# State-space stage: one program in place of rounds, convolution folded into the input projection

## The chip, the cores and the metric

The kernel runs on one core of one Trainium2 chip. The metric is the device time of one execution in microseconds (us). A core has five engines that run their own instruction streams and meet through semaphores: TensorE (PE in the profile), VectorE (DVE), ScalarE (ACT), GpSimd (POOL) and SyncE (SP), which here issues the DMAs.

## What is computed

The program is two layers: a bidirectional state-space block beside attention, then retention beside a mixture of experts. The change touches only the state-space block, for 4 batches of 1024 tokens and 128 channels, in two directions with weights of their own:

```
xz = h @ Win;  x, z = split(xz, 2)                      # 128 -> 128 + 128
x  = silu(sum_k pad(x)[:, k:k+L, :] * Wconv[:, k] + bconv)   # 4 taps, causal
dbc = x @ Wx                                            # 4 + 16 + 16
dt = softplus(dbc[..., :4] @ Wdt + bdt);  Bm, Cm = dbc[..., 4:20], dbc[..., 20:]
hc = exp(dt * A[n]) * hc + dt * Bm[n] * x               # over time, for each of 16 states n
y  = sum_n hc[n] * Cm[n]
y  = (y + Dp * x) * silu(z);  out = y @ Wout
```

## The kernel before

Channels lie on the 128 partitions and time runs along the free axis, so a tile is 128x1024 in fp32. A "round" here is one batch in one direction: 16 steps, one for each state n. There are 8 rounds, q = 0 to 7 (q = 2b + direction).

One step k of the scan goes over five engines. PE spreads the row of B over the partitions into `m_bb` (`spread_b`, L1010); ACT makes the decay `m_da` (`decay`, L1060); DVE multiplies `m_bb` by `m_dtx` in PSUM (L1089) and runs the scan into `m_hs` (L1094); POOL multiplies by the row of C, which SP has fetched into `m_crow`, into `m_hc` (L1113); PE adds that into `m_y` with an identity product (`sum_y`, L1026). `m_hs`, `m_hc` and `m_bb` have two buffers each, `m_da` and `m_crow` four. Hence scan k waits for `m_hc` of step k-2, `m_hc` k waits for `sum_y` of k-2, and `spread_b` k waits for scan k-2. Engines run their instructions in the order of the program, so each wait holds what stands behind it.

While one round is scanned, the next is prepared: `prepare_pe`, `prepare_ac`, `prepare_ve` and `prepare_sp` slot pieces of it behind chosen steps n. They are the two input projections into the single PSUM tile `m_z`, the convolution (one multiply and three multiply-adds on DVE, L923 and L927), the small products, the three bf16 parts of B (`m_bparts`, with the residue `m_bres`, L934 and L937), softplus (L943, L945 and L948 on DVE, an exp and a log on ACT) and dt times x (`m_dtx`, L950, DVE).

The order of the work is written out by hand. A block (`scan_round`) holds the two rounds of one batch. It runs three times in a loop and once more written out. Each block ends with both gates done, the output product, the copy, the addition of the input, a barrier of all engines and the clearing of the semaphores. Ahead of the blocks stand one that loads the weights and one that prepares the first round. The attention phase follows.

Of the kernel before, what the change touches and what calls it, by code (L numbers as in the profile page):

```python
# [771 lines left out]

def phase_mamba(nc, d, keep):
# [8 lines left out]
    PARTS = 3 * 32
    rows = d["bc_rows"]
    with ExitStack() as ctx:
        sb = lambda n, s, t=fp32: ctx.enter_context(nc.sbuf_tensor(n, s, t))
# [29 lines left out]
        halves = [slice(h * HALF, (h + 1) * HALF) for h in range(2)]

        with nc.Block() as block:
            @block.sync
            def _(sp):
                n = 0  # L820
                for i in range(2):
                    q = f"m{i + 1}_"
                    col = lambda a: a.rearrange("(c o) -> c o", o=1)
                    for dst, src in ((w_in[:, i, :], d[q + "Win"]), (w_x[:, i, :], d[q + "Wx"]),
                                     (w_dt[:, i, :], d[q + "Wdt"]), (w_out[:, i, :], d[q + "Wout"]),
                                     (w_conv[:, i, :], d[q + "Wconv"]), (a_log[:, i, :], d[q + "Alog"]),
                                     (vec[:, i, 0:1], col(d[q + "bconv"])), (vec[:, i, 1:2], col(d[q + "bdt"])),
                                     (vec[:, i, 2:3], col(d[q + "Dp"]))):
                        sp.dma_start(dst, src).then_inc(S["load"], 16)
                        n += 16  # L830
                sp.dma_start(pick[:, :, :], d["pick"]).then_inc(S["load"], 16)
                sp.wait_ge(S["load"], n + 16)

            @block.scalar
            def _(ac):
                ac.wait_ge(S["load"], 16 * 19)
                ac.activation(a_neg[:, :, :], a_log[:, :, :], ACT.Exp).then_inc(S["expA"], 1)

            @block.vector
            def _(ve):  # L840
                ve.wait_ge(S["expA"], 1)
                ve.tensor_scalar(a_neg[:, :, :], a_neg[:, :, :], -1.0, None, ALU.mult).then_inc(S["a"], 1)
                ve.memset(x_pad[:, 0:W], 0.0).then_inc(S["pad"], 1)
                ve.memset(x_pad[:, L + W:L + 2 * W], 0.0).then_inc(S["pad"], 1)
# [8 lines left out]
        def prepare_pe(pe, j, b, q, n):  # L853
# [4 lines left out]
            h_b = lambda h: K["h_T"][:, bass.ds(b * L + h * HALF, HALF)]  # L858
            xs_j = lambda h: xs[:, j, halves[h]]
            if n == 0:  # L860
                if q:
                    pe.wait_ge(S["dtz"], q)
                project(z, w_in[:, j, 0:DI], h_b, "xmm")
            elif n == 2:
                pe.wait_ge(S["xcp"], q + 1)
                project(z, w_in[:, j, DI:2 * DI], h_b, "zmm")
            elif n == 7:
                pe.wait_ge(S["zcp"], q + 1)
                pe.wait_ge(S["xs"], q + 1)
                project(z[0:DR + 2 * DS, :], w_x[:, j, :], xs_j, "dbcmm")  # L870
            elif n == 9:
                pe.wait_ge(S["dbccp"], q + 1)
                project(z[0:PARTS, :], w_b[:, j, :], xs_j, "bmm")
            elif n == 11:
                pe.wait_ge(S["bres"], q + 1)
                project(z, w_dt[:, j, :], lambda h: dbc[0:DR, halves[h]], "dtmm")

        def prepare_ac(ac, j, q, n):
            rev = slice(None) if j == 0 else slice(None, None, -1)
            if n == 1:  # L880
# [1128 lines left out]
```

## Time and profile before

| | us |
|---|---|
| median of 3 runs | 2868.59 (2867.59 to 2874.52) |
| profiled execution | 2863.7 |
| its span, first to last instruction | 2861.9 |
| state-space stage: loads of its weights begin | 163.3 |
| first multiply of the scan (L1089) | 215.0 |
| last scan ends | 828.2 |
| addition of the input in the last block (L1103) ends | 840.3 |

Times within the trace are microseconds from the start of the span. A row of the timeline gives start, duration, engine, line, operation and tiles, with how long the engine sat idle before it and what released it. PE shows a matmul of fp32 operands as two records.

### The profile page before, as it was taken

What the parts mean: (1) busy time and instruction counts of PE and PEld (TensorE: products, weight loads), DVE (VectorE), ACT (ScalarE), POOL (GpSimd) and SP (SyncE); (2) the same over time, 40 slices, a digit from 0 to 9 for tenths busy, and PEclk for the clock granted to TensorE, in tenths of its full rate; (3) what the DMA queues carried; (4) which work ended last, traced back from release to release, by engine and by line L of the source; (5) the groups of instructions that cost most, each with busy time, mean ns of one, the idle gap of its engine ahead of it and who ended that gap; (6) DMA issues with size and microseconds to landing.
All of it is one profiled execution on the core that took longest, in us unless ns stands there. A gap on an engine that the chain in (4) does not pass through costs nothing. (4 is left out here: it accounts for less than half of the span.)

```text
span 2861.9 us, 38263 instructions
## 1 busy us (share of the span) xinstructions
PE 2210.2 (77%) x13573; PEld 1057.6 (37%) x13604; DVE 1912.6 (67%) x2366; ACT 1498.8 (52%) x2184; POOL 803.1 (28%) x645
## 2 busy tenths in 40 slices
PE   3417767676743699999999993499998688869998
PEld 2302222222210122222222221256665466656666
DVE  3529979898966488888888851677665499961111
ACT  2424344343410477777777773254545499973333
POOL 2205545454560000000000000334232288870000
PEclk8658989787885799999999997599999899989999
DMA  2314233232323112121111002000000300000000
GB/s 86 132 36 141 98 118 114 90 117 90 112 74 96 38 43 76 39 63 52 52 63 50 21 2 73 0 2 2 1 2 1 74 1 1 1 1 5 8 8 11
DMA packets 70962, 142.69 MB, mean 50 GB/s; under 512 B 28384, under 2 KB 37384, under 8 KB 67208
## 3 DMA queue, kind: packets, MB, share of 16 engines
q1 hardware_dynamic: 70792, 140.45, 15.0%
q8 instruction: 103, 1.69, 0.2%
q14 instruction: 67, 0.55, 0.1%
HBM read 121.99 MB, written 17.99 MB: 49 GB/s over the span
## 5 line engine op out<-in xcount | busy, mean ns | idle before, releaser
L678 ACT ACTIVATE b_probs<-b_score 128x512 f32<-128x512 f32 x1056 | 556.5, 602 | 328.8 <-PE b_score L617 314.8
L708 DVE TENSOR_REDUCE b_mpart<-b_small 128x2 f32<-128x1024 f32 x512 | 603.6, 1222 | 185.0 <-PE b_small L593 183.7
L1113 POOL TENSOR_TENSOR m_hc<-m_hs,m_crow 128x1024 f32<-128x1024 f32 x128 | 323.4, 2529 | 351.5 <-DVE m_hs L1094 162.1
L617 PE MATMUL b_score<-b_q,b_k 77*128 77x512 bf16 x1024 | 320.6, 388 | 38.9 <-DMA b_qx<-b_mparts 35.0
L1026 PE MATMUL m_y<-m_hc,ident 128*128 128x512 f32 x512 | 283.1, 682 | 31.5 <-POOL m_hc L1113 26.9
L1094 DVE TENSOR_TENSOR_SCAN m_hs<-m_da,m_bb 128x1024 f32<-128x1024 f32 x128 | 292.7, 2287 | 15.9 <-POOL m_hc L1113 11.6
L593 PE MATMUL b_small<-b_km,b_qm 50*128 50x512 bf16 x1024 | 209.0, 405 | 56.5 <-DMA b_qm<-q_mask 37.5
L1010 PE MATMUL m_bb<-m_bparts,m_pick 96*128 96x512 bf16 x256 | 88.9, 437 | 145.4 <-DVE m_hs L1094 120.0
L1060 ACT ACTIVATE m_da<-m_dt,m_aneg 128x1024 f32<-128x1024 f32 x128 | 141.1, 1141 | 103.4 <-DVE m_hs L1094 89.9
L593 PEld LDWEIGHTS b_small<-b_km,b_qm 50*128 50x128 bf16 x1024 | 49.2, 93 | 361.1 <-issue 245.8
L1688 PE MATMUL e_l<-phi,xn_T 128*128 128x256 f32 x512 | 130.0, 398 | 60.8 <-DVE e_e L1727 47.9
L757 POOL CAST b_mparts<-b_mrow 33x128 bf16<-33x128 f32 x16 | 4.5, 281 | 609.5 <-DVE b_mrow L720 609.5
L1867 ACT ACTIVATE f_exT<-f_l 128x512 f32<-128x512 f32 x128 | 76.0, 597 | 188.5 <-PE f_l L1843 120.2
L1026 PEld LDWEIGHTS m_y<-m_hc,ident 128*128 128x128 f32 x512 | 107.2, 216 | 161.0 <-issue 95.4
L1089 DVE TENSOR_TENSOR m_bb<-m_dtx,m_bb 128x1024 f32<-128x1024 f32 x128 | 155.3, 1213 | 12.3 <-PE m_bb L1010 12.3
L1853 PEld LDWEIGHTS f_a<-f_y,f_exT 128*128 128x128 f32 x1024 | 133.4, 191 | 50.7 <-issue 46.3
L617 PEld LDWEIGHTS b_score<-b_q,b_k 77*128 77x128 bf16 x1024 | 78.3, 97 | 194.7 <-issue 68.0
L1853 PE MATMUL f_a<-f_y,f_exT 128*128 128x129 f32 x1024 | 135.1, 275 | 5.6 <-DVE f_o L1912 4.0
L637 PE MATMUL b_acc<-b_probs,b_v 128*32 128x512 f32 x1024 | 138.1, 612 | 0.0
L637 PE MATMUL b_acc<-b_probs,xn_T 128*32 128x512 f32 x1024 | 136.4, 605 | 0.0
L1842 PE MATMUL f_l<-xn_T,phi 128*128 128x512 f32 x256 | 133.6, 604 | 0.2 <-issue 0.2
L1700 PE MATMUL e_g<-e_w,mo_T 128*128 128x256 f32 x512 | 124.5, 387 | 8.6 <-DVE e_w L1712 5.1
(281 smaller groups left out, 3618.6 us busy)
## 6 DMA issues: line engine op xcount, KB each, us to landing
m_crow<-bc_rows SPq DMA_DIRECT2D x128, 512.0 KB, 3.6
b_k<-k_parts SPq DMA_DIRECT2D x48, 192.0 KB
b_q<-q_parts SPq DMA_DIRECT2D x144, 64.0 KB
v_tiles<-a_vb SPq DMA_DIRECT2D x4, 2048.0 KB, 6.4
b_v<-v_tiles SPq DMA_DIRECT2D x2, 2048.0 KB, 8.2
xn_T<-v_tiles SPq DMA_DIRECT2D x2, 2048.0 KB, 8.2
q_parts<-a_spq SPq DMA_DIRECT2D x4, 768.0 KB, 3.9
k_parts<-a_spk SPq DMA_DIRECT2D x4, 768.0 KB, 5.4
```

The source lines that it names most:

```text
L593: mm = pe.matmul(out[:, i * HALF:(i + 1) * HALF], qm[G % 2][64 * i:64 * i + MK, pair, t * P:(t + 1) * P], km[G % 2][64 * i:64 * i + MK, pa ...
L617: mm = pe.matmul(out[:, :], kb[g][0:ROWS, j, t * P:(t + 1) * P], qb[g][0:ROWS, j, h * HALF:(h + 1) * HALF], start=True, stop=True)
L637: mm = pe.matmul(acc[32 * j:32 * j + 32, :], v_b[b % 2][:, n % 8, AG * g + j, :], probs[:, m % 8, :], start=(n % 8 == 0), stop=(n % 8 == 7))
L678: ac.activation(probs[:, m % 8, :], score[m % 3][:, :], ACT.Exp).then_inc(S["score_read"], 1)
L708: ve.tensor_reduce(mpart[:, s2, i:i + NT + 1:NT, h], src[:, :].rearrange("p (i n) -> p i n", i=2), AX.X, ALU.max).then_inc(S["small_read"], 1)
L1026: mm = pe.matmul(y[:, halves[h]], K["ident"][:, :], hc[:, k % 2, halves[h]], start=(k % DS == 0), stop=(k % DS == DS - 1))
L1060: ac.activation(da[:, k % RING, :], dt[:, i, :], ACT.Exp, scale=a_neg[:, i, n:n + 1]).then_inc(S["da"], 1)
L1089: ve.tensor_tensor(bb[k % 2][:, :], dtx[:, i, :], bb[k % 2][:, :], ALU.mult).then_inc(S["dbx"], 1)
L1094: ve.tensor_tensor_scan(hs[:, k % 2, :], da[:, k % RING, :], bb[k % 2][:, :], 0.0, ALU.mult, ALU.add)\
L1113: nc.gpsimd.tensor_tensor(hc[:, k % 2, :], hs[:, k % 2, :], c_row[:, k % RING, :], ALU.mult)\
L1842: pe.matmul(logit[q % 3][:, :], K["phi"][:, i * P:(i + 1) * P], K["xn_T"][:, at:at + HALF], start=True, stop=False)
L1853: mm = pe.matmul(acc[t][:, :], exT[:, r % RING, t * P:(t + 1) * P], y[:, u // 2 % 2, i, :], start=(i == 0), stop=(i == ST - 1))
```

## The change

The state-space stage becomes one block without loop or inner barrier.

- `load_mamba` allocates the weights earlier, and their 19 DMAs are issued by SP at the end of its list in the very first block (`phase_prepare`). Wconv is now fetched as a row broadcast to all partitions.
- Before the first round POOL makes eight 128x128 matrices `m_wtap`, the x half of Win times one tap of Wconv. The convolution is then four accumulated matmuls for each half of the tile, on shifted columns of `h_T` (in `prepare_pe`, n == 5). The four DVE operations and the padded copy go.
- The residue `m_bres`, the low part of B, dt times x, the multiplication by silu(z) and the addition of the input move from DVE to POOL. ACT copies B's product out of PSUM for that, and makes dt before softplus and its absolute value with two activations (Identity, Abs).
- The output product is written to `m_z`, and the scan goes on while the last sums of the round before, its gate and its output product are finished: the gate on DVE stands behind step n = 1 and on POOL likewise, the product on PE at n = 3, the copy on ACT at n = 4, the addition on POOL at n = 5.

The core of the diff:

```diff
+            if n == 5:
+                if q:
+                    pe.wait_ge(S["dabs"], q)
+                if q >= 2:
+                    pe.wait_ge(S["ocp"], q - 1)
...
+                for h in range(2):
+                    for s in range(DC):
...
+                        mm = pe.matmul(z[:, lo:hi], w_tap[:, j, DC - 1 - s, :], K["h_T"][:, at + lo + by:at + hi + by],
+                                       start=(s == 0), stop=(s == DC - 1), skip_group_check=True)
+                mm.then_inc(S["xmm"], 1)
+            elif n == 6:
+                pe.wait_ge(S["xs"], q + 1)
+                project(z, w_in[:, j, DI:2 * DI], lambda h: K["h_T"][:, at + h * HALF:at + (h + 1) * HALF], "zmm")
...
+            if n == 12:
+                ve.wait_ge(S["dtz"], q + 1)
+                ve.wait_ge(S["dln"], q + 1)
+                ve.scalar_tensor_tensor(dt[:, j, :], dt[:, j, :], 0.0, dtx[:, j, :], ALU.max, ALU.add).then_inc(S["dt"], 1)
...
+            if n == 10:
+                po.wait_ge(S["bf"], q + 1)
+                po.wait_ge(S["bhi"], q + 1)
+                nc.gpsimd.tensor_tensor(b_res[:, :], b_res[:, :], b_parts[:, j, :], ALU.subtract).then_inc(S["bres"], 1)
+            elif n == 12:
+                po.wait_ge(S["bmid"], 2 * (q + 1))
...
+                nc.gpsimd.tensor_tensor(b_parts[64:96, j, :], b_res[64:96, :], b_parts[64:96, j, :], ALU.subtract).then_inc(S["blo"], 1)
+                po.wait_ge(S["blo"], q + 1)
+                po.wait_ge(S["dt"], q + 1)
+                po.wait_ge(S["xs"], q + 1)
+                nc.gpsimd.tensor_tensor(dtx[:, j, :], dt[:, j, :], xs[:, j, :], ALU.mult).then_inc(S["dtx"], 1)
...
+                for k in range(ROUND):
+                    q, n = k // DS, k % DS
+                    if k + 2 < ROUND:
+                        spread_b(k + 2)
+                    if n == 3 and q:
+                        project_out(q - 1)
+                    if q + 1 < Q:
+                        prepare_pe(pe, q + 1, n)
+                    if n == 2 and q:
+                        sum_y(k - 2)
+                    if k and not (n == 1 and q):
+                        sum_y(k - 1)
...
-        with nc.Fori(0, B - 1) as b:
-            scan_round(b, last=False)
-        scan_round(B - 1, last=True)
```

On PE the pieces of the preparation stand at other places of a round. Before, from step n = 8 of a block's first round on (`m_wx`, `m_wb` and `m_wdt` are the small products):

```order
L1010 MATMUL m_bb<-m_bparts,m_pick 128x512 x2
L1026 MATMUL m_y<-m_hc,ident 128x512 x2
L1010 MATMUL m_bb<-m_bparts,m_pick 128x512 x2
L856 MATMUL m_z<-m_xs,m_wb 96x512 x2
L1026 MATMUL m_y<-m_hc,ident 128x512 x2
L1010 MATMUL m_bb<-m_bparts,m_pick 128x512 x2
L1026 MATMUL m_y<-m_hc,ident 128x512 x2
L1010 MATMUL m_bb<-m_bparts,m_pick 128x512 x2
L856 MATMUL m_z<-m_dbc,m_wdt 128x512 x2
L1026 MATMUL m_y<-m_hc,ident 128x512 x2
```

A free step lies between two pieces. Now, from step n = 5 of the second round to n = 8:

```order
L967 MATMUL m_bb<-m_bparts,m_pick 128x512 x2
L850 MATMUL m_z<-h_T,m_wtap 128x512
L850 MATMUL m_z<-h_T,m_wtap 128x511
L850 MATMUL m_z<-h_T,m_wtap 128x510
L850 MATMUL m_z<-h_T,m_wtap 128x509
L850 MATMUL m_z<-h_T,m_wtap 128x512 x4
L987 MATMUL m_y<-m_hc,ident 128x512 x2
L967 MATMUL m_bb<-m_bparts,m_pick 128x512 x2
L832 MATMUL m_z<-h_T,m_win 128x512 x2
L987 MATMUL m_y<-m_hc,ident 128x512 x2
L967 MATMUL m_bb<-m_bparts,m_pick 128x512 x2
L832 MATMUL m_z<-m_xs,m_wx 36x512 x2
```

The eight convolution matmuls stand between a spread and the sum of the step before it, and five steps in a row now carry a piece.

On POOL there was nothing between the products with C. Before, the looped block and the written-out one, 32 steps each (L94 are barriers and the clearing of semaphores):

```order
L1113 TENSOR_TENSOR m_hc<-m_hs,m_crow 128x1024 x32
L983 UNCONDITIONAL_BRANCH
L94 ISA x8
L1117 REGISTER_ALU
L1117 COMPARE_AND_BRANCH
L1106 UNCONDITIONAL_BRANCH
L1113 TENSOR_TENSOR m_hc<-m_hs,m_crow 128x1024 x32
```

Now, from step 3 of the third round to step 1 of the fourth:

```order
L1105 TENSOR_TENSOR m_hc<-m_hs,m_crow 128x1024 x4
L1091 TENSOR_TENSOR mo_T<-m_ob,xn_T 128x1024
L1105 TENSOR_TENSOR m_hc<-m_hs,m_crow 128x1024 x5
L921 TENSOR_TENSOR m_bres<-m_bres,m_bparts 96x1024
L1105 TENSOR_TENSOR m_hc<-m_hs,m_crow 128x1024 x2
L926 TENSOR_TENSOR m_bparts<-m_bres,m_bparts 32x1024
L930 TENSOR_TENSOR m_dtx<-m_dt,m_xs 128x1024
L1105 TENSOR_TENSOR m_hc<-m_hs,m_crow 128x1024 x5
```

The branches and barriers are gone, and five kinds of side operation (the gate's product stands behind the last row shown) are in line with `m_hc`, two of them in one place.

## Rows read from the trace of the kernel before

**Rows 1.** Window: stretch, length, then PE, PEld, DVE, ACT, POOL busy, PEclk, DMA, GB/s

```profile
213.00:841.00 628.00, 445.68 (x940) 159.10 (x940) 558.98 (x346) 249.66 (x228) 323.43 (x128) 0.85 0.31 109
```

**Rows 2.** Groups by line, 190 to 835 us: busy, mean ns; idle before, releaser

```profile
L1113 POOL TENSOR_TENSOR m_hc<-m_hs,m_crow 128x1024 f32<-128x1024 f32 x128 | 323.4, 2529 | 351.5 <-DVE m_hs L1094 162.1 <-PE m_y L1026 120.9 <-issue 68.1
L1094 DVE TENSOR_TENSOR_SCAN m_hs<-m_da,m_bb 128x1024 f32<-128x1024 f32 x128 | 292.7, 2287 | 15.9 <-POOL m_hc L1113 11.6
L1089 DVE TENSOR_TENSOR m_bb<-m_dtx,m_bb 128x1024 f32<-128x1024 f32 x128 | 155.3, 1213 | 12.3 <-PE m_bb L1010 12.3
L1060 ACT ACTIVATE m_da<-m_dt,m_aneg 128x1024 f32<-128x1024 f32 x128 | 141.1, 1141 | 103.4 <-DVE m_hs L1094 89.9 <-DVE m_dt L948 13.2
...
L927 DVE SCALAR_TENSOR_TENSOR m_conv<-m_xpad,m_wconv,m_conv 128x1024 f32<-128x1024 f32 x21 | 26.7, 1270 | 0.0
L950 DVE TENSOR_TENSOR m_dtx<-m_dt,m_xs 128x1024 f32<-128x1024 f32 x8 | 24.0, 3002 | 0.3
...
L1079 DVE SCALAR_TENSOR_TENSOR m_gated<-m_xs,m_vec,m_y 128x1024 f32<-128x1024 f32 x8 | 10.1, 1268 | 23.4 <-PE m_y L1026 23.4
...
L890 ACT ACT_TABLE_LOAD x7 | 9.0, 1283 | 33.1 <-DVE m_conv L927 33.1
```

**Rows 3.** Timeline of steps without side work, last round

```profile
815.57 2.29 DVE L1094 TENSOR_TENSOR_SCAN m_hs<-m_da,m_bb 128x1024 f32<-128x1024 f32 x1
...
817.77 1.21 DVE L1089 TENSOR_TENSOR m_bb<-m_dtx,m_bb 128x1024 f32<-128x1024 f32 x1
...
817.93 2.35 POOL L1113 TENSOR_TENSOR m_hc<-m_hs,m_crow 128x1024 f32<-128x1024 f32 x1 [1.09 <-DVE m_hs L1094]
...
819.01 2.29 DVE L1094 TENSOR_TENSOR_SCAN m_hs<-m_da,m_bb 128x1024 f32<-128x1024 f32 x1
```

**Rows 4.** Timeline of PE work back to back, first round

```profile
233.20 1.88 PE L1026 MATMUL m_y<-m_hc,ident 128*128 128x512 f32 x4
...
234.91 0.60 PE L1010 MATMUL m_bb<-m_bparts,m_pick 96*128 96x512 bf16 x2
...
235.35 1.88 PE L1026 MATMUL m_y<-m_hc,ident 128*128 128x512 f32 x4
```

**Rows 5.** Timeline, a POOL and a DVE product that overlap

```profile
279.52 3.26 POOL L1113 TENSOR_TENSOR m_hc<-m_hs,m_crow 128x1024 f32<-128x1024 f32 x1 [1.09 <-DVE m_hs L1094]
...
280.59 3.27 DVE L950 TENSOR_TENSOR m_dtx<-m_dt,m_xs 128x1024 f32<-128x1024 f32 x1
```

**Rows 6.** Timeline at block boundaries: last scan, first multiplies of blocks 2, 4

```profile
357.62 2.29 DVE L1094 TENSOR_TENSOR_SCAN m_hs<-m_da,m_bb 128x1024 f32<-128x1024 f32 x1
...
377.62 1.23 DVE L1089 TENSOR_TENSOR m_bb<-m_dtx,m_bb 128x1024 f32<-128x1024 f32 x1 [3.16 <-PE m_bb L1010]
...
697.01 1.23 DVE L1089 TENSOR_TENSOR m_bb<-m_dtx,m_bb 128x1024 f32<-128x1024 f32 x1 [2.96 <-PE m_bb L1010]
```

**Rows 7.** Timeline, start of the stage

```profile
163.29 0.37 SPq L829 DMA_DIRECT2D m_win<-in_L_attn_m_Win_dram  x1
...
178.25 3.40 PE L856 MATMUL m_z<-h_T,m_win 128*128 128x512 f32 x4 [21.10 <-PEq L95]
...
215.00 1.23 DVE L1089 TENSOR_TENSOR m_bb<-m_dtx,m_bb 128x1024 f32<-128x1024 f32 x1 [3.03 <-PE m_bb L1010]
```

**Rows 8.** Timeline, end of the stage

```profile
825.90 2.29 DVE L1094 TENSOR_TENSOR_SCAN m_hs<-m_da,m_bb 128x1024 f32<-128x1024 f32 x1
...
839.02 1.23 DVE L1103 TENSOR_TENSOR mo_T<-m_ob,xn_T 128x1024 f32<-128x1024 f32 x1 [3.71 <-ACT m_ob L1052]
```

**Rows 9.** Windows of 2 us around a gap of PE (columns as in rows 1)

```profile
285.00:287.00 2.00, 0.00 (x0) 0.00 (x0) 1.97 (x2) 0.00 (x0) 0.00 (x0) 0.99 0.19 64
287.00:289.00 2.00, 1.62 (x3) 0.80 (x4) 1.97 (x3) 1.15 (x1) 1.60 (x1) 0.50 0.00 0
...
291.00:293.00 2.00, 2.00 (x7) 1.05 (x6) 1.97 (x2) 0.00 (x0) 1.66 (x1) 1.00 0.66 238
```

**Rows 10.** Timeline, SP's issue of the weights: its last one

```profile
171.68 0.46 SPq L831 DMA_DIRECT2D m_pick<-in_pick_dram  x1
```

More of the change, by code:

```diff
@@ L819, in _ @@
             def _(sp):
[L820 to L830, printed above, removed]
@@ new lines, in _ @@
+                for n in range(DS):
+                    prepare_ac(ac, 0, n)
+                ac.wait_ge(S["a"], 1)
+                decay(0)
+                decay(1)
+                for k in range(ROUND):
+                    q, n = k // DS, k % DS
+                    if k + 2 < ROUND:
+                        decay(k + 2)
+                    if n == 4 and q:
+                        copy_out(q - 1)
+                    if q + 1 < Q:
+                        prepare_ac(ac, q + 1, n)
+                copy_out(Q - 1)
@@ L845, in _ @@
+                ve.wait_ge(M["in"], 16 * len(M["loads"]))
                 ve.memset(w_b[:, :, :], 0.0).then_inc(S["wb"], 1)
@@ L848, in _ @@
                     ve.tensor_copy(w_b[:, :, 32 * a:32 * a + DS], w_x[:, :, DR:DR + DS]).then_inc(S["wb"], 1)
-        S.clear()
-        def prepare_pe(pe, j, b, q, n):
-            def project(out, lhsT, rhs, sig):
-                for h in range(2):
-                    mm = pe.matmul(out[:, halves[h]], lhsT, rhs(h), start=True, stop=True)
-                mm.then_inc(S[sig], 1)
[L858 to L876, printed above, removed]
@@ new lines, in _, with gate, add_input @@
+                gate(Q - 1)
+            @block.gpsimd
+            def _(po):
+                def gate(q):
+                    po.wait_ge(S["y1"], q + 1)
+                    nc.gpsimd.tensor_tensor(gated[:, :], gated[:, :], zs[:, q % 2, :], ALU.mult).then_inc(S["y2"], 1)
+                def add_input(b):
+                    po.wait_ge(S["ocp"], 2 * b + 2)
+                    at = slice(b * L, (b + 1) * L)
+                    nc.gpsimd.tensor_tensor(K["mo_T"][:, at], ob[:, :], K["xn_T"][:, at], ALU.add).then_inc(S["mo"], 1)
+                po.wait_ge(M["in"], 16 * len(M["loads"]))
+                for j in range(2):
+                    for s in range(DC):
+                        nc.gpsimd.tensor_tensor(w_tap[:, j, s, :], w_in[:, j, 0:DI], M["w_row"][:, j, :, s], ALU.mult).then_inc(S["wtap"], 1)
+                for n in range(DS):
+                    prepare_po(po, 0, n)
+                for k in range(ROUND):
+                    q, n = k // DS, k % DS
+                    po.wait_ge(S["h"], k + 1)
+                    po.wait_ge(S[f"c{k % RING}"], 16 * (k // RING + 1))
+                    if k >= 2:
+                        po.wait_ge(S["ysum"], k - 1)
+                    nc.gpsimd.tensor_tensor(hc[:, k % 2, :], hs[:, k % 2, :], c_row[:, k % RING, :], ALU.mult).then_inc(S["hc"], 1)
+                    if n == 1 and q:
+                        gate(q - 1)
+                    if n == 5 and q and q % 2 == 0:
+                        add_input(q // 2 - 1)
+                    if q + 1 < Q:
+                        prepare_po(po, q + 1, n)
+                gate(Q - 1)
+                add_input(B - 1)
```

429 lines of the change are left out of this document (194 added, 235 removed).

## Prediction

> **What bounds the kernel now.** I read the stage's window first: of 628 us DVE is busy for 559, PE for 446, POOL for 323, ACT for 250 [rows 1]. The idle columns of the groups confirm it: DVE hardly waits in front of its scans (15.9 us in 128) or multiplies (12.3), while POOL and ACT wait mostly for the scan [rows 2]. So DVE sets the pace inside a round. A step without side work takes 819.01 - 815.57 = 3.44 us from scan to scan: the scan's 2.29 and the multiply's 1.21, slightly overlapped [rows 3].
>
> The second cost is the block boundary. The last scan of the first block ends at 357.62 + 2.29 = 359.91 and the next block's first multiply starts at 377.62: 17.7 us with no scan [rows 6]. There are three of these.
>
> From first multiply to first multiply the looped blocks average (697.01 - 215.00) / 3 = 160.7 us, 80.3 a round [rows 6, 7]. The last block runs from 697.01 to the end of the last scan, 825.90 + 2.29 = 828.2: 131.2 us [rows 6, 8]. It is written out without a loop and prepares one round, not two; 131.2 + 17.7 is 11.8 short of 160.7, about one preparation's work on DVE. So I give long straight-line code no price of its own.
>
> **The change, part by part.** *What leaves DVE.* Three conversions of the convolution at 1.27, dt times x at 3.00 (3.27 when it meets a POOL product, [rows 2, 5]) and smaller ones. What stays in a round is 16 steps of 3.44, one softplus step of about 1.2 (the shape of the multiply) and one gate of 1.27: 57.5 us [rows 2, 3]. If DVE never waited, a round would be 57.5.
>
> *What PE gets.* Back to back, a sum takes 234.91 - 233.20 = 1.71 us of PE and a spread 235.35 - 234.91 = 0.44; their results come about 0.17 later [rows 4]. A step is 2.15, within 3.44. An fp32 product over both halves is 1.71. The convolution is eight products where a sum is two, so 4 x 1.71 = 6.83. A round then costs PE 16 x 2.15 + 6.83 + 4 x 1.71 (z, the two small ones, dt) + 1.71 (output) = 49.8 us at this clock. That is under 57.5 in the mean, but n = 5 to 9 hold 5 x 2.15 + 6.83 + 4 x 1.71 = 24.4 us of it against 17.2 of DVE's steps. PE is behind there, and with two buffers of each tile DVE can't run ahead.
>
> *What POOL gets.* The product is 2.35 us undisturbed [rows 3]. The residue, the low part, dt times x and the gate are of that kind, one each a round, the addition every second: 4.5 x 2.35 = 10.6. With 16 x 2.35 = 37.6 POOL has 48.2 us, also below 57.5 in the mean; but each side product stands ahead of an `m_hc`.
>
> *A round step by step.* I take t = 0 at the end of scan 2 and follow the queues with these durations; ACT's 1024-column operations are put at 1.0 to 1.15 and its table loads at 1.28 [rows 2]. PE was kept from sum 0 until now: sums 0 and 1 run to 4.0, so `m_hc` 2 ends at 4.9 and scan 4 at 7.3 (0.4 late). The output product runs 4.4 to 6.1. Scan 5 ends at 10.7, spread 7 follows, and the convolution runs 11.2 to 18.1. Behind it wait sum 4 (to 19.8), then `m_hc` 6 (20.1 to 22.45; it needs sum 4's result), then scan 8, which ends at 24.8 where 21.0 was due: 3.8 lost. Now each step of PE carries a projection, 3.86 us: sum 5 ends at 24.3, sum 6 at 28.1, sum 7 at 32.0, sum 8 at 36.2. DVE follows through `m_hc` (sum k-2, product k, scan k+2): scan 9 ends at 29.3, scan 10 at 33.1, scan 11 at 37.0, scan 12 at 41.2. From 8 to 12 that is 16.4 for 13.8, and 6.4 lost in all since scan 5. The absolute value leaves ACT at 36.8, exp and log with a decay and a table load between end at 41.35, so the softplus step finds its input as scan 12 ends and scan 13 ends at 46.2. On POOL the residue holds `m_hc` 11 to 43.6, `m_hc` 12 ends at 45.95, the low part at 48.3, dt times x at 50.7 and `m_hc` 13 at 53.05. So scan 15 starts at 53.1, 2.3 after its multiply: it ends at 55.4. Scans 16, 17, the gate and scan 18 follow at 58.8, 62.3, 63.5 and 67.0. A round is 67.0 us: 57.5 and 9.5 of waits, made by PE from 5 to 12 and by POOL at 15.
>
> *The clock.* In this walk PE has nothing to do from 62.8 to 67.1. In the trace a gap of this size (no PE work from 283 to 287) is followed by granted clock 0.50, the 1.2 GHz level, and by 1.00 some 4 us of work later [rows 9]. If it falls there, both sums take double until about t = 4: `m_hc` 2 starts at 4.7, not 2.6, and scan 4 is 2.2 late. A smaller gap (2.9, ahead of sum 13) may do it again where PE has slack. I add 3.0 and take 70.0 us; without falls 67.0, and twice the price 73.
>
> *Start and end.* The block that loads weights and waits goes, but the 19 DMAs are issued in the first block: 163.29 to 172.14, 8.85 us [rows 7, 10], of which I put 3.5 on the path, since SP would have waited there for `gdir` anyway (nothing at best, 8.85 at worst). The first projection then starts after the taps, at about 165.6 instead of 178.25. The first convolution, half of it at 1.2 GHz (4 x 0.85 by [rows 7]), takes 8.5; from there the chain (x, z, two small products, dt, exp, log, then the parts of B and dt times x on POOL) comes to the first multiply at 203.0, with the 3.5 at 206.5 against 215.00: 8.5 saved. At the end the gate's second half and the addition run on POOL, 2.35 for 1.23 each: 2.3 lost.
>
> *Sum.* First multiply 206.5; scan 2 of the first round ends 10.4 later, 216.9; seven periods of 70.0 bring 706.9; from scan 2 to scan 15 of the last round, which prepares nothing, 13 x 3.44 = 44.7 and 0.5 for the late start: 752.1 against 828.2. That is 76.1 saved, less 2.3: 73.8. The profiled execution was 2863.7, so 2789.9. It lies 4.9 under the median of 2868.59; in terms of medians I say 2795.
>
> The bounds: periods of 67.0 give 21 less, 2774. Periods of 73 and the whole issue time give 21 + 5 more, 2821. If POOL's side products take 3.3 us where they meet DVE's [rows 5], at most 4.5 x 0.95 = 4.3 a round, 30 more: 2825, and 2851 with both terms before.
>
> **A rule that speaks against the change.** A 1024-column product of two SBUF tiles is 1.23 us on DVE (L1103) and 2.35 on POOL [rows 3, 8]. The Trainium skill, GPSIMD Engine Reference, section 4.1 Engine selection, says to keep elementwise multiplies and adds on VectorE, GpSimd being about twice as slow for two inputs. The trace agrees, 1.9 times. By the rule alone the move would lose 1.12 us each time; by the rows it wins as long as POOL's 48 us stay under DVE's 57.5.
>
> **Rivals.**
> *POOL sets the pace.* In the trace `m_hc` takes 3.26 where it met dt times x on DVE, and that took 3.27 [rows 5]. After the change both kinds run on POOL, one behind the other; DVE keeps one product of two SBUF tiles (softplus), so I expect about one long product a round. But `m_hc` averages 2.53 over the stage [rows 2], and POOL also waits for ACT's parts of B and for softplus at n = 12. If the wait there grows by 6 us, `m_hc` 13 does too, and nothing takes it up: a round of 76, seven times 6 more, 2837. Chance 0.25, taken with any other way in which rounds come to 73 to 79.
> *PE at the lower clock.* PE's 49.8 us hold at 2.4 GHz; at 1.2 GHz a round needs 99.6. The stage's mean was 0.85 [rows 1], with stretches at 0.50. The rounds become longer than the 80.3 of now when the mean falls below 49.8 / 80.3 = 0.62 of full clock; with 0.50 throughout, seven rounds of 99.6 give 2795 + 207 = 3002, slower. Against it: PE is busier now, and steady steps ran at 1.00. Chance 0.05.
> *Nothing gained.* What DVE no longer does comes back as waits in full: rounds at 80 with the boundary gone into them, 2865. Chance 0.03.
> *More gained.* Another order of PE and POOL events than I walked, with fewer waits: rounds of 65 or less, 2760 and down to 2707 at 57.5. Chance 0.09.
> The forecast, rounds from 66 to 73, has 0.58.
>
> **How the numbers follow.** Predicted is the forecast's 2795. The range 2768 to 2838 leaves out the slow half of what is above 76 us a round, the lower clock, and rounds below 66. A measurement of this kernel tells about 0.3% (9 us) from no change: the forecast, the rival POOL and the larger gain are faster, and 0.93 with the tail of the second; within 0.3% 0.02; slower 0.05.
>
> **What would show it.** Right: no pause of DVE between batches; scan-to-scan of 3.44 at n = 3, 4 and 6, an interval near 7 from scan 7 to scan 8, four near 4 behind it, and one near 5.7 from scan 14 to scan 15, with `m_hc` as releaser; DVE in the scan stage about 57.5 busy of 70 a round; `m_hc` near 2.4. Wrong: a granted clock under 0.7 in the stage; POOL busy without gaps; a first multiply later than 215; a later start of every phase in front of the stage by more than 9 us; waits of DVE for `m_da`, which would put ACT's table loads on the path.

## The result, and the profile after

The changed kernel takes 2802.61 us (median of 4, 2800.24 to 2806.72) against 2868.28 us: ratio 0.9775, 95% interval 0.9762 to 0.9788. That is 65.7 us faster where 73.6 were forecast, inside the range of 2768 to 2838. The profiled execution took 2804.8 us, its span is 2803.0.

The head of the page of the changed kernel, busy us and share of the span by engine, and the window from the first multiply to the last scan (columns as in [rows 1]):

```profile
span 2803.0 us, 38116 instructions
PE 2211.9 (79%) x13669; PEld 1068.3 (38%) x13700; DVE 1827.8 (65%) x2280; ACT 1516.5 (54%) x2200; POOL 869.0 (31%) x689
```

```profile
213.00:763.00 550.00, 440.80 (x1010) 167.58 (x1011) 483.47 (x270) 259.77 (x237) 371.83 (x158) 0.91 0.35 120
```

The scan stage takes 550 us where it took 613 from first multiply to last scan. DVE is busy 88% of it where it was 91% (555 us of 613 from the first multiply to the end of the last scan), with 72 us less work; PE's 441 us are now 80% of it, not 72%, and its mean clock is 0.91, not 0.85. Nothing is near full: waits hold several engines in turn. The groups of the same stage (columns as in [rows 2]):

```profile
L1105 POOL TENSOR_TENSOR m_hc<-m_hs,m_crow 128x1024 f32<-128x1024 f32 x128 | 300.2, 2351 | 176.8 <-PE m_y L987 143.0 <-DVE m_hs L1074 33.7
L1074 DVE TENSOR_TENSOR_SCAN m_hs<-m_da,m_bb 128x1024 f32<-128x1024 f32 x128 | 292.7, 2287 | 44.5 <-POOL m_hc L1105 41.5
...
L1069 DVE TENSOR_TENSOR m_bb<-m_dtx,m_bb 128x1024 f32<-128x1024 f32 x128 | 154.9, 1210 | 27.5 <-PE m_bb L967 21.9 <-POOL m_dtx L930 5.5
...
L913 DVE SCALAR_TENSOR_TENSOR m_dt<-m_dt,m_dtx 128x1024 f32<-128x1024 f32 x8 | 39.4, 4919 | 38.1 <-ACT m_dtx L901 38.1
...
L926 POOL TENSOR_TENSOR m_bparts<-m_bres,m_bparts 32x1024 bf16<-32x1024 f32 x8 | 22.6, 2823 | 10.9 <-ACT m_bparts L904 9.9
```

Two readings stand against [rows 2]. The product with C waited mostly for the scan (162 us) and now waits for the sums on PE (143 us): PE has become the engine that is waited for. And the one softplus step left on DVE (L913), 1.20 us before at this shape, takes 4.9 in the mean.

The start of the stage in the timeline, then its end:

```profile
166.50 1.28 ACT L1029 ACT_TABLE_LOAD   x1 [20.36 <-PEq L95]
...
173.74 3.83 POOL L1096 TENSOR_TENSOR m_wtap<-m_win,m_wrow 128x128 f32<-128x128 f32 x8 [15.22 <-issue]
175.82 9.28 PE L850 MATMUL m_z<-h_T,m_wtap 128*128 128x512 f32 x16 [15.85 <-POOL m_wtap L1096]
```

```profile
213.11 1.23 DVE L1069 TENSOR_TENSOR m_bb<-m_dtx,m_bb 128x1024 f32<-128x1024 f32 x1 [5.55 <-POOL m_dtx L930]
...
760.78 2.29 DVE L1074 TENSOR_TENSOR_SCAN m_hs<-m_da,m_bb 128x1024 f32<-128x1024 f32 x1
...
775.76 2.34 POOL L1091 TENSOR_TENSOR mo_T<-m_ob,xn_T 128x1024 f32<-128x1024 f32 x1 [4.50 <-ACT m_ob L1018]
```

The block is open at 166.5, yet POOL's first tap product starts at 173.7, released by nothing in the program.

One round of the changed kernel, in pieces. First from gate to gate, 428.03 - 357.29 = 70.7 us; the six distances between the seven gates inside the stage have a mean of 70.8 (five are 70.0 to 70.7, one is 72.5):

```profile
357.29 1.26 DVE L1053 SCALAR_TENSOR_TENSOR m_gated<-m_xs,m_vec,m_y 128x1024 f32<-128x1024 f32 x1
...
428.03 1.25 DVE L1053 SCALAR_TENSOR_TENSOR m_gated<-m_xs,m_vec,m_y 128x1024 f32<-128x1024 f32 x1
```

Its steps 2 to 8, in the timeline:

```profile
362.06 1.03 PE L967 MATMUL m_bb<-m_bparts,m_pick 96*128 96x512 bf16 x2 [4.03 <-DVE m_hs L1074]
362.89 6.12 PE L987 MATMUL m_y<-m_hc,ident 128*128 128x512 f32 x8
...
366.68 2.34 POOL L1105 TENSOR_TENSOR m_hc<-m_hs,m_crow 128x1024 f32<-128x1024 f32 x1 [4.58 <-PE m_y L987]
...
369.16 2.29 DVE L1074 TENSOR_TENSOR_SCAN m_hs<-m_da,m_bb 128x1024 f32<-128x1024 f32 x1 [2.58 <-POOL m_hc L1105]
...
375.64 7.02 PE L850 MATMUL m_z<-h_T,m_wtap 128*128 128x512 f32 x16
...
384.55 2.35 POOL L1105 TENSOR_TENSOR m_hc<-m_hs,m_crow 128x1024 f32<-128x1024 f32 x1 [4.18 <-PE m_y L987]
...
387.03 2.29 DVE L1074 TENSOR_TENSOR_SCAN m_hs<-m_da,m_bb 128x1024 f32<-128x1024 f32 x1 [0.95 <-POOL m_hc L1105]
```

and its clock, in windows of 6 us:

```profile
362.00:368.00 6.00, 5.94 (x9) 2.50 (x10) 4.54 (x4) 1.15 (x1) 1.42 (x2) 0.50 0.07 29
368.00:374.00 6.00, 6.00 (x17) 2.17 (x16) 4.81 (x3) 2.64 (x3) 3.98 (x3) 1.00 0.50 162
```

PE stands idle for 4.0 us and comes back at 1.2 GHz (0.50). The two sums take 6.12 us together, where back to back at full clock they would take 3.6, and most of that falls on the first: the product behind it starts at 366.68, 3.8 us after the sum began. Scan 4 waits 2.58 us for that product. Then the convolution holds sum 4, sum 4 holds product 6, and that holds scan 8. The steps 12 to 15 of the same round:

```profile
405.15 4.64 POOL L1105 TENSOR_TENSOR m_hc<-m_hs,m_crow 128x1024 f32<-128x1024 f32 x2
...
405.42 5.45 DVE L913 SCALAR_TENSOR_TENSOR m_dt<-m_dt,m_dtx 128x1024 f32<-128x1024 f32 x1
...
409.93 2.92 POOL L926 TENSOR_TENSOR m_bparts<-m_bres,m_bparts 32x1024 bf16<-32x1024 f32 x1
...
412.05 2.29 DVE L1074 TENSOR_TENSOR_SCAN m_hs<-m_da,m_bb 128x1024 f32<-128x1024 f32 x1
412.93 2.35 POOL L930 TENSOR_TENSOR m_dtx<-m_dt,m_xs 128x1024 f32<-128x1024 f32 x1
...
415.24 2.34 POOL L1105 TENSOR_TENSOR m_hc<-m_hs,m_crow 128x1024 f32<-128x1024 f32 x1
...
418.94 2.29 DVE L1074 TENSOR_TENSOR_SCAN m_hs<-m_da,m_bb 128x1024 f32<-128x1024 f32 x1
```

The softplus step begins while POOL makes products 11 and 12 and ends 1.1 us after them. Scan 15 (418.94) finds product 13 done (417.58) and doesn't wait.

The long step has a second effect, on PE. In the timeline of the same round:

```profile
414.39 1.03 PE L967 MATMUL m_bb<-m_bparts,m_pick 96*128 96x512 bf16 x2 [4.87 <-DVE m_hs L1074]
415.22 3.62 PE L987 MATMUL m_y<-m_hc,ident 128*128 128x512 f32 x4
```

PE stands idle for 4.9 us behind the step and comes back at the lower clock again: the sum takes 3.62 us instead of 1.88. No scan waits for it: the intervals there are 3.44 and 3.45.

### The profile page after: what moved, and what is told of

Its sections match the earlier page's. It is cut to its first block and busy times, and to the rows that moved or that the text cites. A ratio compares the mean times of both kernels' runs of the same rounds, so it can differ in the third digit from the quotient of the medians.

```text
span 2803.0 us, 38116 instructions
## 1 busy us (share of the span) xinstructions
PE 2211.9 (79%) x13669; PEld 1068.3 (38%) x13700; DVE 1827.8 (65%) x2280; ACT 1516.5 (54%) x2200; POOL 869.0 (31%) x689
## 5 line engine op out<-in xcount | busy, mean ns | idle before, releaser
L1105 POOL TENSOR_TENSOR m_hc<-m_hs,m_crow 128x1024 f32<-128x1024 f32 x128 | 300.2, 2351 | 176.8 <-PE m_y L987 143.0
L1074 DVE TENSOR_TENSOR_SCAN m_hs<-m_da,m_bb 128x1024 f32<-128x1024 f32 x128 | 292.7, 2287 | 44.5 <-POOL m_hc L1105 41.5
L987 PE MATMUL m_y<-m_hc,ident 128*128 128x512 f32 x512 | 276.4, 670 | 12.6 <-POOL m_hc L1105 12.5
L595 PE MATMUL b_small<-b_km,b_qm 50*128 50x512 bf16 x1024 | 208.5, 405 | 57.5 <-DMA b_qm<-q_mask 38.5
L1683 PEld LDWEIGHTS e_l<-phi,xn_T 128*128 128x128 f32 x512 | 93.9, 193 | 97.9 <-DVE e_e L1722 72.8
```

The lines of the kernel that those rows point to most:

```text
L595: mm = pe.matmul(out[:, i * HALF:(i + 1) * HALF], qm[G % 2][64 * i:64 * i + MK, pair, t * P:(t + 1) * P], km[G % 2][64 * i:64 * i + MK, pa ...
L987: mm = pe.matmul(y[:, halves[h]], K["ident"][:, :], hc[:, k % 2, halves[h]], start=(k % DS == 0), stop=(k % DS == DS - 1))
L1074: ve.tensor_tensor_scan(hs[:, k % 2, :], da[:, k % RING, :], bb[k % 2][:, :], 0.0, ALU.mult, ALU.add)\
L1105: nc.gpsimd.tensor_tensor(hc[:, k % 2, :], hs[:, k % 2, :], c_row[:, k % RING, :], ALU.mult).then_inc(S["hc"], 1)
L1683: mm = pe.matmul(logit[s % 2][:, b, :], K["xn_T"][:, b * L + t * P:b * L + (t + 1) * P], K["phi"][:, c * CW:(c + 1) * CW], start=True, sto ...
```

## The experiments

Each kernel is the changed one with one edit, unless it says otherwise. "First multiply" and "last scan" are positions in the trace; a round is the mean distance between the seven gates. The ratios are against the kernel before, timed beside each.

| kernel | us | ratio (95%) | first multiply | round | last scan ends |
|---|---|---|---|---|---|
| changed kernel | 2802.6 | 0.9775 (0.9762 to 0.9788) | 213.1 | 70.8 | 763.1 |
| e1_prime | 2794.4 | 0.9754 (0.9722 to 0.9786) | 206.8 | 70.6 | 757.3 |
| e2_side_on_dve | 2822.9 | 0.9853 (0.9821 to 0.9885) | 211.1 | 74.3 | 786.5 |
| e3_sum_early | 2785.1 | 0.9719 (0.9688 to 0.9751) | 213.8 | 68.2 | 746.4 |
| e4_relu_psum | 2785.5 | 0.9716 (0.9688 to 0.9743) | 214.8 | 68.2 | 747.3 |
| e5_taps_dve | 2794.5 | one run | 207.0 | 70.7 | 757.8 |
| e6_conv_split | 2794.1 | one run | 213.2 | 70.0 | 757.6 |
| e7_conv_on_dve | 2807.3 | 0.9789 (0.9769 to 0.9809) | 206.4 | 72.4 | 768.3 |
| e8_join | 2762.4 | 0.9626 (0.9607 to 0.9644) | 207.5 | 66.2 | 724.7 |
| e9_dtx_later | 2751.3 | one run | 207.2 | 65.0 | 717.0 |
| e10_spread_out | 2744.4 | 0.9574 (0.9558 to 0.9590) | 207.5 | 64.2 | 710.5 |

Totals scatter by a few us from run to run; positions inside the stage do not, and the verdicts rest on them.

**The wait at the start.** e1_prime:

```diff
                 po.partition_all_reduce(mmr[:, :], mm[:, :], P, bass.bass_isa.ReduceOp.max).then_inc(S["all"], 1)
+                po.wait_ge(S["all"], 1)
+                nc.gpsimd.tensor_tensor(prime[:, :], K["reg_tok"][:, 0:8], K["reg_tok"][:, 0:8], ALU.mult).then_inc(S["prime"], 1)
```

> One tiny GpSimd product (128x8) is put right behind the all-reduce of the phase before the state-space stage; nothing else differs from the changed kernel. Theory A: the first ordinary GpSimd product after an all-reduce waits some 7 us that belong to nothing in the program (the tap products started at 173.7 us where the block stood open at 166.5). Then the tiny product takes that wait, most of it under the end of the phase: tap products start at about 167, the first multiply of the scan at 206 to 207 instead of 213.1, and the total falls by 6 to 7 us. Theory B: the wait belongs to the place (the weights' DMAs, or the start of the new block): the first multiply stays at 213 and nothing changes.

POOL in its timeline:

```profile
158.93 0.37 POOL L409 PARTITION_ALL_REDUCE c_mmr<-c_mm  x1 [24.31 <-issue]
...
166.05 0.19 POOL L411 TENSOR_TENSOR c_prime<-reg_tok 128x8 f32<-128x8 f32 x1 [6.75 <-issue]
...
167.43 3.87 POOL L1099 TENSOR_TENSOR m_wtap<-m_win,m_wrow 128x128 f32<-128x128 f32 x8 [1.19 <-POOLq L95]
```

The 0.19 us product takes a wait of 6.75 us, the taps start as the block opens, and the first multiply stands at 206.8: theory A. e5_taps_dve made the taps on DVE:

```diff
+                for j in range(2):
+                    for s in range(DC):
+                        ve.tensor_tensor(w_tap[:, j, s, :], w_in[:, j, 0:DI], M["w_row"][:, j, :, s], ALU.mult).then_inc(S["wtap"], 1)
                 ve.memset(w_b[:, :, :], 0.0).then_inc(S["wb"], 1)
```

> The eight tap products (128x128) are made by VectorE, which stands idle there, instead of GpSimd; the rest is the changed kernel. The tiny product behind the all-reduce had already moved the first multiply from 213.1 to 206.8 us. Theory A (GpSimd's wait follows the all-reduce and is over by itself while ACT and PE prepare the first round): the convolution starts at about 168 instead of 175.8, the first multiply stands at 205 to 206, and GpSimd's first product, the residue, shows no wait of its own. Theory B (GpSimd pays those 7 us only when its first product comes): the residue starts some 7 us after its inputs and the first multiply stays above 210.

```profile
188.94 1.01 ACT L889 ACTIVATE m_bres<-m_z 96x1024 f32<-96x1024 f32 x1
...
190.10 2.12 POOL L921 TENSOR_TENSOR m_bres<-m_bres,m_bparts 96x1024 f32<-96x1024 f32 x1 [31.57 <-ACT m_bres L889]
```

In its timeline POOL's first product, the residue, starts 0.15 us behind its input: theory A, though the first multiply stands at 207.0, 1 us above its span. The wait is over by then. But the time since the all-reduce is not what ends it. The kernel before, in its timeline:

```profile
155.33 0.37 POOL L406 PARTITION_ALL_REDUCE c_mmr<-c_mm  x1 [24.86 <-issue]
...
216.30 2.29 DVE L1094 TENSOR_TENSOR_SCAN m_hs<-m_da,m_bb 128x1024 f32<-128x1024 f32 x1
...
223.78 4.65 POOL L1113 TENSOR_TENSOR m_hc<-m_hs,m_crow 128x1024 f32<-128x1024 f32 x2 [68.08 <-issue]
```

Its first product with C stands 68 us behind the all-reduce and still starts 5.2 us after scan 0. The row of C was there (issued at 213.74, landed 4.6 us later), and the first products of the three later blocks start within 0.1 us of their scan. Counted from the opening of the block that holds POOL's first product, the start comes after 7.2 us in the changed kernel and 10.0 in the kernel before. What starts the wait is open: no run leaves the all-reduce out.

**The side operations.** e2_side_on_dve:

```diff
-                nc.gpsimd.tensor_tensor(b_res[:, :], b_res[:, :], b_parts[:, j, :], ALU.subtract).then_inc(S["bres"], 1)
+                ve.tensor_tensor(b_res[:, :], b_res[:, :], b_parts[:, j, :], ALU.subtract).then_inc(S["bres"], 1)
...
-                    nc.gpsimd.tensor_tensor(gated[:, :], gated[:, :], zs[:, q % 2, :], ALU.mult).then_inc(S["y2"], 1)
+                    ve.tensor_tensor(gated[:, :], gated[:, :], zs[:, i, :], ALU.mult).then_inc(S["y2"], 1)
```

(and likewise the low part, dt times x and the addition)

> The residue, the low part of B, dt times x, the gate's second product and the addition of the input go back from GpSimd to VectorE, at the same steps; the rest is the changed kernel. Theory A (VectorE sets the pace of a round, and what is taken from it is gained): VectorE gets 4.5 x 1.22 = 5.5 us more a round, and some of it stretched where it meets a GpSimd product, while the waits for PE stay: rounds of about 76 instead of 70.5 us, total up by about 35 to 40 us less 3 at the start and 2 at the end. Theory B (GpSimd is twice as slow and its queue holds the products that the scan waits for, so the move gained nothing): rounds of 70.5 or less, total equal or lower.

The groups of its stage:

```profile
L915 DVE TENSOR_TENSOR m_bparts<-m_bres,m_bparts 32x1024 bf16<-32x1024 f32 x8 | 24.0, 3003 | 1.1 <-ACT m_bparts L904 0.9
L922 DVE TENSOR_TENSOR m_bres<-m_bres,m_bparts 96x1024 f32<-96x1024 f32 x8 | 19.5, 2433 | 28.0 <-ACT m_bres L889 28.0
...
L913 DVE SCALAR_TENSOR_TENSOR m_dt<-m_dt,m_dtx 128x1024 f32<-128x1024 f32 x8 | 9.7, 1215 | 8.4 <-ACT m_dtx L901 8.4
```

Rounds of 74.3, not 76: theory A, with a smaller size. DVE gets 9.5 us (3.0, 2.4, 2.2, 1.2 and half of 1.4 by its groups), and 4.2 come back because the softplus step is at 1.2 again. The reason is in its timeline:

```profile
411.96 1.20 DVE L913 SCALAR_TENSOR_TENSOR m_dt<-m_dt,m_dtx 128x1024 f32<-128x1024 f32 x1
412.12 3.24 POOL L1096 TENSOR_TENSOR m_hc<-m_hs,m_crow 128x1024 f32<-128x1024 f32 x1 [1.09 <-DVE m_hs L1073]
413.19 3.26 DVE L915 TENSOR_TENSOR m_bparts<-m_bres,m_bparts 32x1024 bf16<-32x1024 f32 x1
```

POOL works beside the step here too, but begins 0.16 us after it; in the changed kernel POOL began 0.27 us before it. By the intervals between scans the gate's product adds 2.3 us to a round and the residue 2.1, a wait of scan 12 falls by 0.8, and the interval of step 12, with the low part and dt times x in it, grows by only 0.3. The move to POOL was worth 3.5 us a round; total 20 us.

**The convolution.** e7_conv_on_dve (its core):

```diff
+            if n == 6:
+                ve.wait_ge(S["xcp"], q + 1)
...
+                ve.tensor_scalar(conv[:, :], tap(0), M["w_conv"][:, j, 0:1], None, ALU.mult).then_inc(S["cv"], 1)
+                for k in range(1, DC):
+                    ve.wait_ge(S["cv"], DC * q + k)
+                    ve.scalar_tensor_tensor(conv[:, :], tap(k), M["w_conv"][:, j, k:k + 1], conv[:, :], ALU.mult, ALU.add)\
+                      .then_inc(S["cv"], 1)
```

> The convolution is undone alone: one input projection for x at n = 5, a copy by ACT, one multiply and three multiply-adds on VectorE in one piece behind step 6, and everything behind the second projection one step later. Theory A (VectorE sets the pace, PE holds it back only at 5 to 12): VectorE gets 4.6 us a round, PE loses 5.1 and with them most of the 6.4 us of waits: rounds of 68 to 71, so the convolution on PE alone brought nothing. Theory B (work taken from VectorE is gained in full): rounds of 75 or more, total up by 30 us.

The groups of its stage:

```profile
L912 DVE SCALAR_TENSOR_TENSOR m_conv<-m_xpad,m_wconv,m_conv 128x1024 f32<-128x1024 f32 x21 | 41.5, 1978 | 0.7
...
L909 DVE TENSOR_SCALAR m_conv<-m_xpad,m_wconv 128x1024 f32<-128x1024 f32 x7 | 9.0, 1280 | 0.8 <-ACT m_xpad L863 0.7
```

72.4: between the two, near A. The four operations cost DVE 7.2 us, not 4.6, since here they lie beside POOL's products. With 7.2 us more on DVE the round is only 1.6 longer: the rest is PE's time coming free: the interval from scan 7 to scan 8 is back at 3.44. Most of what the convolution on PE takes from DVE it costs again. Without the taps on POOL the first multiply also comes at 206.4, so the last scan ends only 5.2 us later than in the changed kernel.

**What size has the piece?** e6_conv_split:

```diff
-            if n == 5:
+            if n in (4, 5):
...
-                for h in range(2):
+                for h in (n - 4,):
...
-                mm.then_inc(S["xmm"], 1)
+                if n == 5:
+                    mm.then_inc(S["xmm"], 1)
```

> The convolution's eight matmuls stand in two pieces, one half of the tile at n = 4 and one at n = 5; the rest is the changed kernel. Theory A: PE is behind from step 2 on (both sums there, a lower clock, then the output product at n = 3), so it has no free time before the convolution and works without a pause either way: the piece's size doesn't matter, scan 8 comes at the same time, rounds of 70.0 to 70.5. Theory B: the single piece of 6.8 us is what holds sum 4 and with it scan 8, and two pieces of 3.4 fit into the slack of two steps: rounds of 67 to 69.

PE in its timeline:

```profile
371.05 3.60 PE L850 MATMUL m_z<-h_T,m_wtap 128*128 128x512 f32 x8
374.48 1.88 PE L988 MATMUL m_y<-m_hc,ident 128*128 128x512 f32 x4
376.20 0.60 PE L968 MATMUL m_bb<-m_bparts,m_pick 96*128 96x512 bf16 x2
...
376.63 3.59 PE L850 MATMUL m_z<-h_T,m_wtap 128*128 128x512 f32 x8
```

70.0, theory A: PE works without a pause either way, as the starts show (371.05, 374.48, 376.20, 376.63). From the second round on, the intervals of steps 6 and 7 together are 10.2 to 10.8 us, where they were 10.7 to 11.2.

**The late sum and the clock.** e3_sum_early:

```diff
-                    if n == 2 and q:
-                        sum_y(k - 2)
-                    if k and not (n == 1 and q):
+                    if k:
                         sum_y(k - 1)
```

> The first sum of a round stands at step n = 1 behind its spread (it waits there for the gate) instead of at n = 2; nothing else differs. Theory A: PE then has no gap of 4 us ahead of step 2, its clock stays at full there, scan 4 is not late: a round of 67.5 to 68.2 instead of 70.5 us, total down by 16 to 21 us, mean granted clock of the scan stage above 0.91. Theory B: the 2.6 us are given back further on, at the softplus step or at GpSimd's side products, whose inputs come from ACT and not through the scan: rounds stay within 0.5 of 70.5.

Its first sum of a round, from the timeline, and the window from step 2 on:

```profile
356.77 1.98 PE L987 MATMUL m_y<-m_hc,ident 128*128 128x512 f32 x4 [0.56 <-DVE m_gated L1051]
```

```profile
360.00:366.00 6.00, 4.65 (x12) 1.45 (x12) 5.93 (x5) 1.15 (x1) 4.91 (x3) 1.00 0.34 119
```

Theory A in each point: the sum waits 0.56 us for the gate, the clock stays at 1.00 where it was 0.50, scan 4 follows 3.44 behind scan 3, and five of six rounds are 67.9 or 68.0. Nothing was given back. The edit both removes the gap and moves a sum out of step 2, so it doesn't part the clock's share from the order's.

**The long softplus step.** e4_relu_psum:

```diff
-                ac.activation(dt[:, j, :], z[:, :], ACT.Identity, bias=vec[:, j, 1:2]).then_inc(S["dtz"], 1)
                 ac.activation(dtx[:, j, :], z[:, :], ACT.Abs, bias=vec[:, j, 1:2]).then_inc(S["dabs"], 1)
+                ac.activation(z[:, :], z[:, :], ACT.Relu, bias=vec[:, j, 1:2]).then_inc(S["dtz"], 1)
...
-                ve.scalar_tensor_tensor(dt[:, j, :], dt[:, j, :], 0.0, dtx[:, j, :], ALU.max, ALU.add).then_inc(S["dt"], 1)
+                ve.tensor_tensor(dt[:, j, :], dtx[:, j, :], z[:, :], ALU.add).then_inc(S["dt"], 1)
```

PE's two waits for `dabs` become waits for `dt`; they are not shown.

> ACT makes relu(dt) in place in PSUM (instead of dt in SBUF), and VectorE's softplus step adds the logarithm to it: one operand in PSUM and one in SBUF in place of two in SBUF. The output product and the next projections wait until it is done. Theory A: the 5.45 us of that step come from its two SBUF operands while GpSimd multiplies; it falls to 1.2 to 1.3 us. GpSimd's own chain at n = 12 (product 12, low part, dt times x, product 13) was hidden behind it and takes its place: scan 15 now waits for product 13, rounds of 68.8 to 69.3, total down by 9 to 12 us. Theory B: the whole 4.2 us were on the path: rounds of 66.3, total down by 29. Theory C: the length has another cause, and the step stays above 5 us.

The groups of its stage:

```profile
L1074 DVE TENSOR_TENSOR_SCAN m_hs<-m_da,m_bb 128x1024 f32<-128x1024 f32 x128 | 292.7, 2287 | 59.1 <-POOL m_hc L1105 56.4
...
L913 DVE TENSOR_TENSOR m_dt<-m_dtx,m_z 128x1024 f32<-128x1024 f32 x8 | 9.6, 1198 | 38.4 <-ACT m_dtx L901 38.4
```

The step is 1.20 us: two SBUF operands beside POOL's products made it 5.45. The edit also changes the operation, from one with a scalar to a plain add, but that is not it: in e2 the old form took 1.20, and a plain TENSOR_TENSOR with two SBUF operands took 3.26. The interval from scan 12 to scan 13 falls from 8.83 to 4.57, and the one from scan 14 to scan 15 grows from 3.44 to 5.71, where the scan now waits for product 13 (56.4 us of waits for POOL in the stage, 41.5 before). Net 2.0 a round by these two; the other 0.6 are an interval of step 3 of 5.4 to 5.8 instead of 6.0, and the one long round of the changed kernel (72.5), which is missing here. The mean round is 68.2, 0.6 below A's span and 1.9 above B's: theory A's mechanism, with 0.6 us more gained than it said.

**Joined.** e8_join has the edits of e3, e4, e5 and e6:

> Taps on VectorE, the first sum at n = 1, the convolution in two pieces, relu in PSUM, all together. Theory A (the terms add: 2.5 for the sum, 2.2 for the softplus step, about 1 for the two pieces now that PE has slack before them, 7 to 8 at the start): first multiply at 205 to 206, rounds of 64.5 to 65.5, total about 2756 us against 2802.6 of the changed kernel. Theory B (behind the first limits stands one common one, GpSimd's chain at n = 12 with ACT's exp and log ahead of it): rounds stay at 67 or above, total 2770 or more.

2762.4 us: rounds of 66.2, 0.7 above A's span and below B's 67. The sum came whole, the start with 5.6 us of 7 to 8, the two pieces with about half of their 1 us; the wait of 2.3 us ahead of scan 15 is still there, in its timeline:

```profile
400.71 2.29 DVE L1076 TENSOR_TENSOR_SCAN m_hs<-m_da,m_bb 128x1024 f32<-128x1024 f32 x1 [2.29 <-POOL m_hc L1104]
```

e9_dtx_later moves dt times x behind product 13:

```diff
                 po.wait_ge(S["blo"], q + 1)
+            elif n == 13:
                 po.wait_ge(S["dt"], q + 1)
```

> The joined kernel of before with one edit: GpSimd makes dt times x one step later (n = 13), so the low part and this product no longer stand together ahead of product 13. Theory A (two side products in one place cost what one at a time does not: product 13 is 3.6 us late where about 2.2 are hidden): the interval from scan 14 to scan 15 falls from 5.71 to under 4 us, rounds of 63.9 to 64.5 instead of 66.2, total down by some 13 us. Theory B (the product is then late itself for the next round's first multiply, and the time comes back there): rounds of 66 or more.

The interval to scan 15 is 3.45, theory A; but 1.1 us of the 2.3 come back at once as a wait of the next round's first multiply, B's mechanism, and the round is 65.0, above A's 64.5 and below B's 66. e10_spread_out adds:

```diff
-            if n in (4, 5):
+            if n in (3, 4):
...
-                    if n == 3 and q:
+                    if n == 2 and q:
                         project_out(q - 1)
```

(and the copy at n = 3)

> The kernel with dt times x at n = 13 and, besides, the output product at n = 2 and its copy at n = 3, the convolution's halves at n = 3 and 4, so that step 5 carries nothing on PE. Theory A (what is left of a round over 57.5 us is PE falling behind from one piece after another; a free step gives 1.3 us back): rounds of 61.5 to 63.5 us, total 2730 to 2742. Theory B (the softplus step waits for ACT and the earlier start shows nowhere, or the output product now waits for the gate and holds the sums): rounds no shorter than without this edit, 64 or more.

64.2 us a round against 65.0, and 2744.4 in all: 0.8 gained where A's 61.5 to 63.5 asked for 1.5 to 3.5, and B's threshold of 64 is where it landed; the waits moved to steps 5 to 7 and only partly went. It beats both kernels: 4.3% under the one before and 2.1% under the changed one (0.9574 / 0.9775 = 0.979).

## Why the prediction was right

The 14.9 us between the forecast 2789.9 and the 2804.8 of the profiled execution come apart like this:

| term | forecast | measured | |
|---|---|---|---|
| first multiply | 206.5 | 213.1 | +6.6 |
| first multiply to end of last scan | 545.6 | 550.0 | +4.4 |
| end of last scan to end of the addition | 14.4 | 15.0 | +0.7 |
| from there to the end of the span | 2021.7 | 2024.9 | +3.2 |

*The pace of a round.* The step that DVE sets the pace but PE and POOL hold it back was right. Its size, 70.0 against 70.8, is right in part by luck, as the next paragraph shows. The walk's marks stand in the trace: from scan 7 to 8, "near 7" was forecast and 7.3 to 7.7 measured, then "four near 4" were 3.9, 4.2, 3.9 and 4.3; the clock fell where PE had its gap, and scan 4 waited 2.6 us, where the walk had 0.4 by the order and 2.2 by the clock. In e3 the late scan 4 goes when the gap goes; in e6 the piece's size makes little difference, as it must if PE is behind already. The sum had taken 3.0 us for the clock on top of the 0.4, so it had 0.8 too much there. The gap read from [rows 9] was longer than the four us named: PE's next matmul, at 287.38 us of the trace of before, stood behind 5.5 us without one. The "smaller gap" of 2.9 became one of 4.9 us; the clock fell there too, and it cost no scan anything, as forecast. One of the signs, 3.44 at n = 3, contradicts the walk's own late scan 4: the interval is 6.0.

*Sizes inside it were wrong and nearly cancelled:* 4.2 us too little, 2.3 and 0.8 too much. The softplus step was put at 1.2 us, "the shape of the multiply". It takes 5.45, because unlike the multiply it reads two SBUF tiles and begins while POOL works; with it DVE is busy 61.3 us of a round, not the 57.5 given as a sign. [rows 5] had the mechanism, and the rival POOL counted it as about one long product a round, on the side of the rival instead of in the sum. For scan 15, 2.3 us of wait behind POOL's chain were forecast; they are zero, since the long step lets POOL catch up. e4 shows that they are in part the same time: with the one taken away the other appears. The forecast of "one near 5.7 from scan 14 to scan 15" was wrong in the changed kernel and right to the digit in e4.

The Trainium skill, GPSIMD Engine Reference, section 8 Key points, says that GpSimd's SBUF interfaces are shared with VectorE and that VectorE's instructions with two SBUF inputs contend for them. The trace agrees: 5.45 us beside POOL's products, 1.20 with one operand in PSUM.

*Start.* The step that failed is the 203.0 (206.5 with the issue). The price for the 19 DMAs, 3.5 us, held: the phase behind them starts 3.4 us later. The taps' start did not: POOL's first product after the all-reduce waited, 7.2 us from the open block to 173.74. So the first convolution started at 175.8 and not at 169.1 (165.6 and the 3.5), and from there to the first multiply the forecast's 37.4 us were 37.3. [rows 7] could not show it; the kernel before had its "issue" wait of 68 us in the row of the product with C [rows 2], which I had not asked about.

*The block boundaries* went whole: scans follow each other across batches at the pace of any round. Long straight-line code showed no price.

*The rule against POOL.* By the Trainium skill, GPSIMD Engine Reference, section 4.1 Engine selection, the products should have stayed on VectorE. Each is indeed slower, 2.35 against 1.22; e2 puts them back and loses 3.5 us a round. Here the engine with time to spare wins over the one that is faster, as the rows said. e7 shows the limit of this: the convolution was moved from DVE to an engine that had no time to spare where it was put, and brought 1.6 us of 7.2.

*The end of the program*, 3.2 us, is not the change's: from last scan to end of the span, the profiled executions of the ten kernels of the experiments lie between 2032.5 and 2037.1 us, the changed kernel's was 2039.9.

## What to carry to other kernels

Follow one period of the queues by hand, with the throughput of a back-to-back row for what an engine may issue and the duration of the row for what waits for it: sums of busy time (57.5, 49.8, 48.2 us) said nothing of the 13 us that waits and the stretched step added. The walk found where PE holds the scans; that its total came within 1 us owes something to errors that cancelled. Ask of each operation on VectorE that reads two SBUF tiles whether it begins while a GpSimd product runs or ahead of one, and of each engine whether it has time at the step, not in the mean, before work is moved there. Where several side operations of one kind follow each other in a queue that is double-buffered, put one a step.

## What the runs showed of the hardware that was not expected

- The first ordinary GpSimd product behind a partition all-reduce started late with nothing in the program to wait for: 6.75 us for a 128x8 product placed right behind it, 7.2 where the block opened later. In e5, whose first product came 23.6 us after the block opened, nothing of it was left. In the kernel before it was still there 68 us after the all-reduce: 5.2 us behind the scan, 10.0 behind the opening of the block. What starts it is not shown.
- A VectorE operation with two SBUF operands that began 0.3 us into a pair of GpSimd products ended 1.1 us behind the second: 5.45 us for 1.2. One that began 1.1 us into a single product took 3.26 (e2) and also ended 1.1 us behind it. A GpSimd product that began 0.16 us into such a VectorE operation took 3.24 for 2.35, and the VectorE operation kept its 1.20 (e2). These rows read as two engines that take turns, the one that began first keeping its length; that is a reading of the rows and no run tested it by itself. By it the long product in [rows 5] waited for the softplus step ahead of it, not for dt times x. Scans and multiplies with one operand in PSUM kept 2.29 and 1.21 throughout.
- After 4.0 us without a matmul PE came back at 0.50; in e3, with no gap over 1.5 us at that place, it stayed at 1.00. The gap alone doesn't tell it: at step 12 of e3 the clock also fell, behind gaps of 0.4 and 1.4 us (a sum of 3.28 us instead of 1.88).
